# Run-in of an attention kernel: other order of the first maxima, a joined Holt sum, and idle matmuls

**Profile.** One profiled execution on the slowest core, in us unless ns is written; L12 is line 12 of the kernel. 1 busy time (PEld: TensorE's weight loads), 2 busy tenths in 40 slices (PEclk: granted clock), 3 DMA queues, 4 the chain that ended last, 5 costly groups with the idle time before them and its releaser, 6 DMA issues. The chain is left out here.

```text
span 664.3 us, 10051 instructions; the slowest of 8 cores (650.2 to 664.3 us)
## 1 busy us (share of the span) xinstructions
PE 610.4 (92%) x3634; PEld 335.4 (50%) x3634; DVE 493.1 (74%) x665; ACT 384.2 (58%) x727; POOL 168.5 (25%) x208
## 2 busy tenths in 40 slices
PE   8997999999989999999999998899897898999994
PEld 4452333333323333333333332488776786888883
DVE  5568888877888988988978885368876869554444
ACT  3017887777777877878868878577531242222221
POOL 4994101121394430000000001222003523333220
PEclk9689999999999999999999999999897999999998
DMA  7545110000243321100000000291013122334321
GB/s 200 149 126 129 41 35 0 1 2 1 48 130 98 109 64 42 26 1 0 1 2 1 1 1 1 70 325 66 1 14 99 42 56 54 59 65 94 64 34 33
DMA packets 39753, 38.01 MB, mean 57 GB/s; under 512 B 24198, under 2 KB 28312, under 8 KB 39672
## 3 DMA queue, kind: packets, MB, share of 16 engines
q1 hardware_dynamic: 35544, 28.17, 18.2%
q0 software_dynamic: 4016, 9.19, 4.8%
q10 hardware_dynamic: 144, 0.00, 0.0%
HBM read 23.51 MB, written 1.11 MB: 37 GB/s over the span
## 5 line engine op out<-in xcount | busy, mean ns | idle before, releaser
L613 DVE TENSOR_REDUCE max_part<-p_pair 128x1 f32<-128x1024 f32 x256 | 305.4, 1221 | 57.9 <-PE p_pair L339 56.5
L590 ACT ACTIVATE prob<-p_score 128x512 f32<-128x512 f32 x512 | 270.8, 603 | 77.3 <-PE p_score L356 77.3
L339 PE MATMUL p_pair<-k_rows,q_rows 63*128 63x512 f32 x512 | 198.2, 467 | 18.4 <-ACT prob L590 5.2
L356 PE MATMUL p_score<-q_rows,k_rows 64*128 64x512 f32 x512 | 199.8, 464 | 2.8 <-ACT prob L590 2.8
L339 PEld LDWEIGHTS p_pair<-k_rows,q_rows 63*128 63x128 f32 x512 | 83.3, 187 | 192.1 <-ACT prob L590 143.1
L373 PE MATMUL p_av<-prob,v_ones 128*32 128x512 f32 x1024 | 136.4, 604 | 2.4 <-ACT prob L590 0.7
L356 PEld LDWEIGHTS p_score<-q_rows,k_rows 64*128 64x128 f32 x512 | 82.5, 184 | 12.8 <-ACT prob L590 12.5
L1387 DVE TENSOR_TENSOR act_lo<-gated,act_hi 128x512 fp32r<-128x512 f32 x52 | 48.3, 928 | 47.8 <-ACT act_hi L1276 47.6
L1291 ACT ACTIVATE gated<-p_unit 128x512 f32<-128x512 f32 x36 | 21.6, 599 | 106.2 <-PE p_unit L1086 83.8
L1668 POOL TENSOR_TENSOR gated<-gated,cw_all 128x512 f32<-128x512 f32 x32 | 43.9, 1376 | 112.6 <-ACT gated L1291 70.3
L1084 PE MATMUL p_unit<-h_feat,w_experts_high 128*128 128x512 f32 x144 | 58.2, 404 | 7.0 <-DVE gated L1379 7.0
(11 more groups left out here) (193 smaller groups left out, 704.2 us busy)
## 6 DMA issues: line engine op xcount, KB each, us to landing
cw_all<-cw_kept SPq DMA_DIRECT2D x32, 256.0 KB, 4.8
w_raw<-in_experts SPq DMA_DIRECT2D x17, 384.0 KB, 13.2
k_rows<-k_part SPq DMA_DIRECT2D x96, 64.0 KB, 2.1
q_rows<-y_feat POOLq DMA_DIRECT2D x96, 64.0 KB, 2.6
q_rows<-max_neg SPq DMA_DIRECT2D x128, 0.5 KB, 2.0
ff_raw<-in_ff POOLq DMA_DIRECT2D x8, 256.0 KB, 4.1
x_feat<-in_x_feat SPq DMA_DIRECT2D x4, 256.0 KB, 5.7
x_in<-in_x_own SPq DMA_DIRECT2D x2, 512.0 KB, 7.2
```

The source lines that it names most:

```text
L339: done = nc.tensor.matmul(banks[:, side, :], qs[row:row + MAX_ROW, h, q0:q0 + T], ks[row:row + MAX_ROW, h, kc * C:(kc + 1) * C], start=Tru ...
L356: nc.tensor.matmul(bank[:, :], ks[row:row + SIDE, h, key:key + T], qs[row:row + SIDE, h, c * C:(c + 1) * C], start=True, stop=True).then_i ...
L590: nc.scalar.activation(prob[k // QUAD % 2][:, k % QUAD, :], bank[:, :], ACT.Exp, scale=1.0 / DK ** 0.5).then_inc(act_read, 1)
L613: nc.vector.reduce_max(mpart[n % 2][:, t, kc:kc + 1], pair, AX.X).then_inc(dve_read, 1)
```

**Timings so far.**

- time, median of 3 runs: 664.67 us (661.0 to 666.29)
- the profiled execution: time / span of its slowest core (core 0): 666.08 us / 664.3 us
- spans of the eight cores: 664.3, 664.0, 653.2, 656.5, 655.7, 650.2, 659.5, 653.0 us
- busy on core 0: PE, DVE, ACT, POOL: 610.4, 493.1, 384.2, 168.5 us
- first score matmul of cores 1 to 7 starts at: 48.4, 40.4, 41.2, 41.1, 40.6, 48.9, 43.6 us
- granted clock from 25 to 30 us: 0.50 on cores 0, 1 and 6; 0.69 on core 7; 1.00 on cores 2 to 5

**Computes.**

```python
# x: (4, 2048, 256); DH = 128, H = 8, DK = 16
def mha(xin, ...):
    q = (xin @ wq.T + bq).reshape(b, s, H, DK)   # k and v likewise
    scores = jnp.einsum('bshd,bthd->bhst', q, k) * (1.0 / np.sqrt(DK))
    a = jax.nn.softmax(scores, axis=-1)
    o = jnp.einsum('bhst,bthd->bshd', a, v).reshape(b, s, DH)
    return o @ wo.T + bo

x1 = layernorm(xh + mha(xh, ...))                # xh: the first 128 features of x
xs = holt(x, 0.1, 0.1)                           # level and trend, scanned over the rows
x2 = layernorm(xsh + mha(xsh, ...))              # xsh: the first 128 features of xs
y = jnp.concatenate([x1, x2], axis=-1)
# then a feed-forward block, layer norms, and a mixture of 16 experts (4 per token)
```

**Modification.**

- The values are projected as the first job of the run-in list (as before ahead of the maxima); the wait for all six projected chunks, which stood ahead of the run-in on TensorE, moves to the first keep_busy and to the first Holt level.
- The first unit's maxima are made by key halves: eight matmuls on keys 1024 to 2047, then eight on keys 0 to 1023. Both matmuls of a pair then lie in the same 64 rows. The semaphores of keys and queries are split by half. Other units keep their order.
- The sum of the Holt states comes after the first pair. Its four partial sums are no longer joined by a matmul and a second copy: the state matrix is loaded four times, into 128 rows (4 x 256 KB, issued after head 0's keys), and the level matmuls contract over all 128 rows.
- One idle matmul of 256 columns after each of the first five projected chunks. In the run-in, 6 idle matmuls of 128 columns instead of 13; a pair is followed by one of them, or by a piece of the Holt levels.

```diff
-STACK = HALVES * len(Q_PART)
+STACK = len(Q_PART)
 QK_CHUNKS = NCH + OCH
 QK_ORDER = [("k", 2), ("k", 3), ("q", 0), ("q", 1), ("k", 0), ("k", 1)]
 V_TILES = 2 * TC
-LEVELS_FIRST, LEVELS_STRIDE = QUAD, 8
+LEVELS_FIRST, LEVELS_STRIDE = QUAD, 3
+IDLE = 256
...
-def half_of(m):
-    return (m + LEAD + 1) % HALVES
+def max_of(m):
+    j = m % MAX_JOBS
+    if m < MAX_JOBS:
+        half = 1 - j // HALF_TILES
+        return half, j % HALF_TILES // 2, j % 2, half
+    return (m + LEAD + 1) % HALVES, j // 2 % TC, j // 2 // TC, j // 2 // TC
...
-        dve_at["v", 0, i * V_TILES] = len(dve_at)
         at[6 + 3 * i, 12] = ("v", 1, i * V_TILES)
...
+    def values(i):
+        dve_at["v", 0, i * V_TILES] = len(dve_at)
+        run_in.append(("v", 0, i * V_TILES))
+    for i in range(NT // V_TILES):
+        values(i)
+    pieces = 0
     for m in range(LEAD):
-        if m == HALVES:
-            run_in.append(("join_states",))
-        if m % LEVELS_STRIDE == LEVELS_FIRST and len(act_at) < NCH:
-            act_at["levels", len(act_at)] = len(act_at)
-            run_in.append(("level_states", len(act_at) - 1))
         block(m, run_in)
-        if m % HALVES and m > LEVELS_FIRST:
-            run_in.append(("keep_busy",))
-        if made < len(act_at) and ((m + 1 - LEVELS_FIRST) % LEVELS_STRIDE == LEVELS_STRIDE // 2 or m == LEAD - 1):
-            run_in.append(("levels", made))
-            made += 1
+        pair = m // HALVES
+        if m % HALVES == 0:
+            continue
+        if pair == 0:
+            run_in.append(("states",))
+        elif pair < LEVELS_FIRST:
+            run_in.append(("keep_busy", False))
+        elif (pair - LEVELS_FIRST) % LEVELS_STRIDE == 2 or pieces == 2 * NCH:
+            run_in.append(("keep_busy", True))
+        else:
+            i = pieces // 2
+            if pieces % 2 == 0:
+                act_at["levels", i] = len(act_at)
+            run_in.append(("levels" if pieces % 2 else "level_states", i))
+            pieces += 1
...
-                             (lin[:, :], a["holt_in"]), (lstate[:, :, :], a["holt_state"])):
+                             (lin[:, :], a["holt_in"])):
                 sp.dma_start(dst, src).then_inc(holt_loaded, 16)
...
             for h in range(3):
                 first_keys(h)
+                if h == 0:
+                    for j in range(QUAD):
+                        sp.dma_start(lstate[2 * NT * j:2 * NT * (j + 1), :, :], a["holt_state"]).then_inc(levels_loaded, 16)
...
+            def idle(bank, src, columns):
+                nc.tensor.matmul(bank[:, 0:columns], src[:, 0:T], src[:, 0:columns], start=True, stop=True)
...
-                half, t, kc = half_of(m), j // 2 % TC, j // 2 // TC
+                half, t, kc, _ = max_of(m)
                 side = m % 2
-                if j == 0 and c == 0:
-                    wait_stacked(pe, h, branch + 1)
+                if m < MAX_JOBS:
+                    if m % HALF_TILES == 0:
+                        wait_stacked(pe, h, 1, half)
+                elif m % MAX_JOBS == 0 and c == 0:
+                    for i in range(HALVES):
+                        wait_stacked(pe, h, branch + 1, i)
                 if side == 0:
...
-            def join_states():
-                pe.wait_ge(parts_taken, 1)
-                pe.wait_ge(sel_loaded, 16)
-                nc.tensor.matmul(p_av[0:2 * NT, DH:2 * DH], sel[:, :], state_parts[:, :], start=True, stop=True
-                                 ).then_inc(states_joined, 1)
-            def keep_busy():
-                nc.tensor.matmul(p_av[:, 2 * DH:3 * DH], xT[:, 0:T], xT[:, 0:DH], start=True, stop=True)
+            def keep_busy(states_read):
+                if not states_read:
+                    pe.wait_ge(parts_ready, QK_CHUNKS)
+                idle(p_av if states_read else p_act[SCORES - 1], xT, T)
             def level_of_states(i):
                 bank = act_bank(("levels", i))
                 if i == 0:
-                    pe.wait_ge(states_set, 1)
+                    pe.wait_ge(parts_ready, QK_CHUNKS)
+                    pe.wait_ge(states_taken, 1)
+                    pe.wait_ge(levels_loaded, 16 * QUAD)
                 nc.tensor.matmul(bank[:, :], states[:, :], lstate[:, i * TC:(i + 1) * TC, :].rearrange("s t u -> s (t u)"),
                                  start=True, stop=False)
...
                 project_qk(p_act[i % SCORES], 0, i).then_inc(qk_made, 1)
-            for t0 in range(0, NT, V_TILES):
-                project_v(0, t0)
-            pe.wait_ge(parts_ready, QK_CHUNKS)
+                if i < QK_CHUNKS - 1:
+                    idle(p_av, xT[:, c * C:(c + 1) * C], IDLE)
...
-                nc.scalar.activation(state_parts[:, :], p_av[:, 0:DH], ACT.Copy).then_inc(parts_taken, 1)
-            def take_joined():
-                act.wait_ge(states_joined, 1)
-                nc.scalar.activation(states[:, :], p_av[0:2 * NT, DH:2 * DH], ACT.Copy).then_inc(states_set, 1)
+                nc.scalar.activation(states[:, :], p_av[:, 0:DH], ACT.Copy).then_inc(states_taken, 1)
...
-                n, j = m // MAX_JOBS, m % MAX_JOBS
-                t, kc = j // 2 % TC, j // 2 // TC
+                n = m // MAX_JOBS
+                _, t, _, col = max_of(m)
                 pair = full(("max", m // 2))[:, :, :].rearrange("p a c -> p (a c)")
-                nc.vector.reduce_max(mpart[n % 2][:, t, kc:kc + 1], pair, AX.X).then_inc(dve_read, 1)
+                nc.vector.reduce_max(mpart[n % 2][:, t, col:col + 1], pair, AX.X).then_inc(dve_read, 1)
...
                 "x_feat": sb_early("x_feat", [DH, S]), "w_qkv": sb_early("w_qkv", [DH, BRANCHES, 3 * DH]),
-                "x_half": sb_early("x_half", [T, NT, DH]), "holt_state": sb_early("holt_state", [2 * NT, NT, T]),
+                "x_half": sb_early("x_half", [T, NT, DH]), "holt_state": sb_early("holt_state", [QUAD * 2 * NT, NT, T]),
                 "holt_lin": sb_early("holt_lin", [T, T]), "holt_lout": sb_early("holt_lout", [T, NT, 2 * NT]),
                 "holt_carry": sb_early("holt_carry", [2, 2 * NT]), "holt_first": sb_early("holt_first", [2, DH]),
-                "holt_states": sb_early("holt_states", [2 * NT, DH]),
+                "holt_states": sb_early("holt_states", [QUAD * 2 * NT, DH]),
             }
```

More of the change, by code:

```diff
@@ L102, in block @@
             into.append(("split", (m - 1) // MAX_JOBS))
-    run_in.append(("states",))
-    made = 0
-    for m in range(LEAD):
-        if m == HALVES:
-            run_in.append(("join_states",))
-        if m % LEVELS_STRIDE == LEVELS_FIRST and len(act_at) < NCH:
-            act_at["levels", len(act_at)] = len(act_at)
-            run_in.append(("level_states", len(act_at) - 1))
-        block(m, run_in)
-        if m % HALVES and m > LEVELS_FIRST:
-            run_in.append(("keep_busy",))
-        if made < len(act_at) and ((m + 1 - LEVELS_FIRST) % LEVELS_STRIDE == LEVELS_STRIDE // 2 or m == LEAD - 1):
-            run_in.append(("levels", made))
-            made += 1
+    def values(i):
[4 more added lines that the diff above has]
+    pieces = 0
+    for m in range(LEAD):
+        block(m, run_in)
+        pair = m // HALVES
[13 more added lines that the diff above has]
+            pieces += 1
     for n in range(UNITS_A):
@@ L159, in attention @@
         qk_f = sb("qk_f", [DH, C])
-        state_parts = sb("state_parts", [T, DH])
         xs = sb("x_smooth", [DH, S])
@@ L177, in attention @@
         idle_set = sem("idle_set")
-        sel_loaded = sem("sel_loaded")
         bv_loaded, turned, turned_late = sem("bv_loaded"), sem("w_turned"), sem("w_turned_late")
@@ L184, in attention @@
         qk_made, hi_made, parts_ready, stacked = (
[L185 to L188, removed]
+            sem("qk_made"), sem("hi_made"), sem("parts_ready"), [[sem(f"stacked{i}_{h}") for h in range(H)] for i in range(HALVES)])
+        first_queries, later_queries = (
+            [[sem(f"{k}_queries{i}_{h}") for h in range(H)] for i in range(HALVES)] for k in ("first", "later"))
+        states_summed, states_taken, levels_loaded = (
+            sem("states_summed"), sem("states_taken"), sem("levels_loaded"))
         act_full, act_read, dve_full, dve_read = sem("act_full"), sem("act_read"), sem("dve_full"), sem("dve_read")
@@ L205, in stack_keys @@
                 queue.dma_start(ks[SIDE * half + j:SIDE * (half + 1):ROW_STEP, h, :].bitcast(F32),
-                                k_part[part][h:DH:H, half * KEYS:(half + 1) * KEYS].bitcast(F32)).then_inc(stacked[h], 16)
+                                k_part[part][h:DH:H, half * KEYS:(half + 1) * KEYS].bitcast(F32)).then_inc(stacked[half][h], 16)
         def turn_weights(branch):
@@ L221, in stack_queries, with wait_stacked @@
                     queue.dma_start(qs[SIDE * half + j:SIDE * (half + 1):ROW_STEP, h, :].bitcast(F32),
[L222 to L227, removed]
+                                    q_part[part][h:DH:H, :].bitcast(F32)).then_inc(done[half][h], 16)
```

(42 more changed lines are left out.)

**After the run.** Run time went up by 1.3%.

The change made the kernel slower: a ratio of 1.0133 to the kernel before (95% interval 1.0082 to 1.0183), 672.75 us against 663.0 us by the medians of all executions; the profiled execution took 671.42 us. On another chip the same kernel gave 1.0136 (1.0035 to 1.0236).

What follows compares the result with a forecast made beforehand. TensorE's fixed order ahead of the first score was taken as the bound. Terms summed to 0.5 to 1 us later than core 5 or 3 before, 657.3 us undisturbed; possible clock drops made it 658.5 us, range 653.5 to 666.

Steps and rivals of the forecast that it cites:

- The filled gaps should make that rarer: Ahead of the first score: filled TensorE gaps make full clock drops, three of eight cores before, rarer; about 8 us.
- A possible wait of 1 us for the fourfold matrix: Run-in: TensorE may wait 1 us for the state matrix loaded four times, helping cancel the savings.
- About 0.45 us more each: First unit's eight pairs: matmuls run one after the other, about 0.45 us more per pair, 3.6 us in all.
- The undisturbed sum, 657.3 us: Whole kernel if no core drops its clock: 0.5 to 1 us later than core 5 or 3 before.
- 3.6 - 3.2 - 0.4 - 0.57 + 1.5 + 1: Run-in, in us: serial pairs, less seven idle matmuls, join and key wait, plus idle matmuls between chunks and matrix wait.
- the move of the states' sum: Run-in: the sum of the Holt states moves behind the first pair; no size of its own given.
- The way to the other side: Run-in: the matrix wait brings the low clock, 8 us plus 2 us, 672 us; slower by over 1% had 0.06.

Runs made afterwards that it cites:

- the Holt part put back: The changed kernel with the state matrix loaded once, ahead of head 0's keys, and the partial sums joined by a matmul and second copy; 668.1 us, ratio 1.0063.

**Why the prediction was wrong.**

**The main cause.** The kernel lost because TensorE ran the run-in, the stretch ahead of the first score, at 1.2 GHz on all eight cores, for 14 to 38 us, where before the change it did so on three cores for 17 us. Eleven idle matmuls put into the changed kernel ahead of the wait for the state matrix, and nothing else, held 2.4 GHz on all eight cores up to the first score; the first score then came at 42.0 to 44.0 us in place of 48.4 to 58.8 us, and the ratio to the kernel before was 1.0045 in place of 1.0133. The span of the mean core was 3.1 us above that of the kernel before, in place of 8.2 us (twice the standard error is 1.1 and 2.4 us).

Two parts of the change bring the low clock, each by itself in the kernel before. One is the state matrix, loaded four times behind head 0's keys, and TensorE's wait for it: alone it made waits of 4.5 to 6.7 us, the clock fell on all eight cores, and the mean core lost 7.4 us, though the ratio was only 1.0047, as the slowest cores of the kernel before had already fallen. In the change this wait took 2.9 to 4.7 us. The other is the first unit's pairs with both matmuls in the same 64 rows: alone they made 1.016 and 8.4 us on the mean core, with the clock falling on five cores in the profiled execution. The two losses do not add up: the whole change made 8.2 us. In the change one of them is enough: with the old pairs put back all cores still fell, and with the single load and the join put back, so that this wait was gone, they all fell too. With both taken out of the change the ratio was 1.0031, an interval that holds 1, and the mean core 1.9 us (2.3) above that of the kernel before; five cores still fell, in or right behind waits of 2.7 to 4.8 us for keys. How the loss of the change splits between the two is not settled, and why these pairs bring the clock down in some surroundings and not in others, as with the eleven idle matmuls, stays open.

**"The filled gaps should make that rarer."** This is the step that failed. The prediction took the idle gap ahead of the first pair for the thing that brings the low clock, saw the change fill gaps between the projected chunks, and gave most weight to one or no core falling; all eight fell. It did not reckon with the gap that the change opens later, nor with a fall without a gap. With the single load and the join put back, TensorE of core 5 was busy for 8.00 of 8 us and the clock fell all the same. The Trainium skill, "TensorE: Matmul & The Clock Gate", Part 1, says that the clock is gated by how busy TensorE has been recently, with 1.2 GHz as the resting state. The falls inside the waits agree with it, on 13 of 16 cores of the changed kernel 1.2 to 2.7 us after the wait began. Core 5 does not agree, if busy means the busy time of the profile, and there the measurement decides.

**"A possible wait of 1 us for the fourfold matrix."** Mis-sized: 2.9 to 4.7 us. The loads stand in SyncE's queue behind the six copies of head 0's keys, half of which wait for the last projected chunk; on core 2 they were issued at 21.6 to 23.2 us and landed 3.6 to 8.2 us later, while the DMA engines were busy 96 to 104% of the time from 25 us on. With the load and the join as before the ratio fell to 1.0063.

**"About 0.45 us more each" for pairs one after the other.** Too high: from the start of a pair to the start of the next instruction it was 0.66 us (24.89 to 25.55 us on core 2 after), against 0.43 us side by side on core 5 before:

```profile
22.20 0.50 PE L339 MATMUL p_pair<-k_rows,q_rows 63*128 63x512 f32 x2
22.63 0.49 PE L441 MATMUL p_av<-x_feat 128*128 128x128 f32 x2
```

That is 0.23 us more, 1.8 us for eight, where 3.6 us stood. The direct cost was half of what was expected; what these pairs did to the clock was the cost, and the prediction had no term for it. The Trainium skill, "TensorE: Matmul & The Clock Gate", Part 3, says that a matmul over fewer than 128 rows leaves most of the array idle, and that packing several into it lets them run at once; 0.43 us for two in different row halves against 0.66 us in the same half agrees.

**The undisturbed sum, 657.3 us.** Its written terms come to 1.9 us (3.6 - 3.2 - 0.4 - 0.57 + 1.5 + 1), not 0.5 to 1 us, unless the move of the states' sum, which has no figure, gives the rest. And 657.3 us is core 3's span of 656.5 us plus 0.8 us; from core 5, with 650.2 us, it would be 651 us, and the time of the profiled execution was 1.8 us above its longest span. The nearest kernel to the assumed one is the changed kernel with the eleven idle matmuls. Its first score came at 42.0 to 44.0 us, 1.4 to 3.4 us later than on core 5 before (40.60 us). Its cores ended at 653.2 to 663.2 us, not at 657.3 us: TensorE waited 1.7 to 6.5 us for rows of maxima at 54 to 61 us, and the clock was at 1.2 GHz there for 3 to 10 us. The prediction put nothing behind the first score. That wait came in both kernels with the fourfold matrix whose cores kept 2.4 GHz in the run-in or lost it for 3 us only, up to 6.9 us, and was at most 1.1 us on such cores with a single load. By this comparison the fourfold matrix costs time even where the clock holds; no run isolates it, and its path was not found. Kernels with a single load had cores that ended near the sum, 651.7, 655.9 and 654.4 us with the key halves alone and 652.4, 655.6 and 653.2 us with old pairs and the rest of the change, but the slowest core of eight sets the time, and others had fallen.

**The way to the other side.** The prediction named it: the wait for the matrix brings the low clock, and the time is 672 us. The median was 672.75 us. The mechanism was seen, for one of the two parts, and given a chance of 0.06, although the change puts a megabyte of loads in behind the keys, on cores of which three had fallen after gaps of 1 to 2 us. The figure is luck: its terms, 8 us of clock and 2 us more, put on 657.3 us make 667.3 us.

**What to carry to other kernels.**

Read the granted clock of every core in the stretch that a change touches, and price each new wait twice: its own length, and the work behind it at half clock. Here the same list of work took 27.3 us with the wait left empty and 15.2 us with it filled. Before a load is made four times as large, look at what the DMA engines are doing in the window where it must land and at where its consumer stands; moving the loads ahead of the keys only moved the wait to the keys. Two matmuls of 63 rows side by side in different row halves took 0.43 us, in the same half 0.66 us, and a rearrangement that put them into the same half to start sooner made a ratio of 1.016. Where the time is that of the slowest core, look at the mean of the cores too: a loss on all eight can hide behind a core that was slow before.

**What the runs showed of the hardware that was not expected.**

- The clock of TensorE fell with the engine busy without a break: on core 5 with the Holt part put back, busy 2.00 of 2 us in each window from 22 to 28 us, granted clock 1.00, 0.99, 0.50. That core's low stretch lasted from 26 to 50 us of unbroken work.
- The length of a low stretch varies widely for one kernel: 14 to 38 us over the eight cores of the changed kernel, 10 to 17 us in the kernel before with the fourfold matrix, 34 to 41 us with the old pairs and six idle matmuls. What ends it was not found.
- Idle matmuls of 128 columns in an unbroken row took 0.25 us each, against 0.42 us from start to start between pairs.
